# Conditional attention and gated low-rank FFN on one core: part of the first z in float32r, one pair's bias masks on GpSimd, and a new order of loads and VectorE work at the start

## The chip, the cores and the metric

One core of a Trainium2 chip. The metric is the device time of one execution in microseconds (us), as the median of several executions. Beside it there is one profiled execution, from which all rows below come. The engines are TensorE (PE in the rows, PEld its weight loads), VectorE (DVE), ScalarE (ACT), GpSimd (POOL) and SyncE (SP, which only issues transfers). ACTq and SPq are issues of transfers on those engines.

## The reference

For 32 samples x of 64 x 1024 (float32):

```python
h = gelu(embedding @ W0 + b0); h = gelu(h @ W1 + b1)
att = softmax(h @ W2 + b2)                      # 32 x 8
y = einsum('boi,bih->boh', einsum('bk,koi->boi', att, weight), x) + (att @ bias_k)[:, :, None]
Q, K, V = y * sign_q, y * sign_k, y * sign_v    # per head, 4 heads of 256
x = x + where(causal, sigmoid(4 * scale * Q K^T), 0) @ V
c = grouped_conv1d(x, 9 taps) + context + bias
scores = (c @ Wq.T) @ keys.T                    # 64 experts, the best 16 kept
gate = softmax over the best 16
z = c @ A_w.T                                   # 512 = 64 experts x 8
x = x + ((z * gate) @ B_w.T) * 2.0
```

## The kernel before

Two samples make a pair: 128 rows, so there are 16 pairs. Work runs in steps, and every engine has its own written list of it: `step(a, c, f)` does the attention of pair a, the convolution of pair c (one behind) and the FFN of pair f (two behind). Four steps at the start are written out, a loop runs over the middle ones, and two close it. `is_first`, `is_second`, `is_third` and `is_last` are true only in the written-out steps. Engines wait for each other by semaphores; within an engine, and on the transfer queues of SP and of ScalarE, everything goes in the written order.

Precision: a product of float32 operands is either done in float32 directly, or by three passes in the rounded type float32r, high x high, high x low and low x high, where the high part is a rounded copy and the low part is what the rounding left. x_hi, x_lo, m_hi, m_lo, c_hi, c_lo, a_hi, a_lo, b_hi, b_lo, zt_hi and zt_lo are such parts. ScalarE makes most of the high ones. VectorE and GpSimd make the low ones.

The step that the diff touches most is the third: a is the third pair, c the second, f the first. TensorE's order in it is: first z (`z_first(1)`, `z_first(0)`: 16 float32 products of c_sb with a_raw, with the query's turn and the routing product inside the second half), scores, four convolution groups (a group is two float32 products of toep_sb with xg; xg are regrouped rows of x1, brought by eight transfers per pair), the masked scores times the weights wn_sb (`m_product`), the turn of the gated z, four more groups, the attention product (`attn_x`), the first output product in three passes (`out_first`), of which the last needs b_lo.

VectorE's order in it: attention result and residual of the second pair, three `a_low` (remainders of A), two `bias_mask` (`bm`), `router` (expert choice, then the gating `zg` in the same function), `masked` (masked scores `attnT`, then `cprod` and the bias sum `cvec`), half of c_sb, `m_low`, `zt_low`, the other half of c_sb, then four `b_low` two by two, around attention results.

SP issues in it: five xg of the second pair, then the weights wn_sb of the third pair (two transfers), then the weights and the x of the fourth. ScalarE issues the other three xg (`regroup_rest`) and the loads of the third and fourth quarter of B (`b_load`). GpSimd makes kT for the third pair ahead of the step and x_lo in it.

## Time and profile before

| what | value |
|---|---|
| median of 3 runs | 353.96 us (353.87 to 354.0) |
| profiled execution, its own time | 353.48 us |
| its span, first to last instruction | 351.60 us |
| TensorE busy | 98% of the span |
| granted TensorE clock, mean | 1.000 of full speed |

A duration read in the trace belongs to the profiled execution, whose time is 1.88 us over its span and 0.48 us under the median. Matmuls are pipelined and their ends are modelled, so that the starts of a run of matmuls say more than the busy sums.

### The profile page before, as it was taken

Reading aid. Unit: us, or ns where it says so; the run is one execution under the profiler, and the core shown is the slowest. Engines: PE = TensorE matmul, PEld = TensorE weight load, DVE = VectorE, ACT = ScalarE, POOL = GpSimd, SP = SyncE. Lnnn points to the kernel's source line nnn. Section 1 sums busy time; section 2 is a strip of 40 time slices with the busy share of each in tenths; the row PEclk is TensorE's granted clock in tenths of the full one; section 3 lists DMA queues with packets and bytes.
Section 4 is the critical chain, followed back from the end, with each engine's and each line's share of the span. In section 5 each row is a group of like instructions: output and inputs, shape, how many; then the busy total and the mean of one; then the engine's idle time right before and its main releaser. Section 6 shows DMA issues by size and latency. Waiting matters only on the chain.

```text
span 351.6 us, 8063 instructions
## 1 busy us (share of the span) xinstructions
PE 345.4 (98%) x2811; PEld 320.4 (91%) x2811; DVE 229.7 (65%) x635; ACT 84.4 (24%) x169; POOL 110.9 (32%) x84
## 2 busy tenths in 40 slices
PE   7999999999999999999999999999999999999996
PEld 6789889999899999989899998989999898999895
DVE  5878997847565674756568475655847565583543
ACT  5325460402213040221304022130402213030210
POOL 4345027132242413224241322424132242411110
PEclk9999999999999999999999999999999999999999
DMA  6968545324242433414252251424225142502202
GB/s 222 363 181 251 115 152 118 87 82 88 95 77 86 103 82 88 107 58 84 79 111 78 85 111 60 82 74 111 83 86 110 55 87 76 106 5 80 42 30 91
DMA packets 41319, 35.87 MB, mean 102 GB/s; under 512 B 16400, under 2 KB 33368, under 8 KB 41304
## 3 DMA queue, kind: packets, MB, share of 16 engines
q1 hardware_dynamic: 38516, 29.82, 33.4%
q10 hardware_dynamic: 2788, 5.85, 5.0%
q8 instruction: 9, 0.15, 0.2%
q14 instruction: 6, 0.05, 0.1%
HBM read 17.65 MB, written 9.46 MB: 77 GB/s over the span
## 4 chain that ended last, share of the span: by engine, by line
PE 90%; DVE 5%; SPq 1%; DMA 1%; issue 1%; ACT 1%; POOL 0%; ACTq 0%; DVEq 0%; POOLq 0%
PE ps_c L1267 16%; PE ps_y L1206 8%; PE ps_z L1335 7%; PE ps_z L1392 7%; PE ps_z L1391 7%; PE ps_z L1396 7%; PE ps_z L1344 7%; PE ps_z L1336 7%; PE ps_y L1250 6%; PE ps_s L1224 4%; PE ps_s L1235 2%; PE ps_t L1352 2%; SPq L364 1%; DMA xg<-x_sb 1%; DVE a_lo L863 1%
## 5 line engine op out<-in xcount | busy, mean ns | idle before, releaser
L548 POOL TENSOR_TENSOR c_lo<-c_sb,c_hi 128x1024 fp32r<-128x1024 f32 x15 | 36.0, 2399 | 126.6 <-ACT c_hi L729 120.0
L1267 PE MATMUL ps_c<-toep_sb,xg 128*128 128x128 f32 x512 | 64.4, 278 | 0.4 <-DMA xg<-x_sb 0.4
L1267 PEld LDWEIGHTS ps_c<-toep_sb,xg 128*128 128x128 f32 x512 | 59.9, 191 | 1.7 <-DMA xg<-x_sb 0.5
L1335 PE MATMUL ps_z<-a_hi,c_hi 128*128 128x264 f32 x224 | 60.0, 300 | 0.0
L517 POOL TENSOR_TENSOR kT<-yT,qk 128x512 f32<-128x512 f32 (+1 forms) x32 | 32.2, 1027 | 79.0 <-DVE yT L880 79.0
L1336 PE MATMUL ps_z<-a_lo,c_hi 128*128 128x264 f32 x224 | 56.6, 283 | 0.0
L1060 DVE TENSOR_TENSOR o_sb<-ps_z,x_sb 128x512 f32<-128x512 f32 x30 | 20.7, 691 | 49.2 <-PE ps_z L1396 49.2
L1391 PE MATMUL ps_z<-b_hi,zt_hi 128*128 128x512 f32 x112 | 43.7, 390 | 0.0
L1392 PE MATMUL ps_z<-b_lo,zt_hi 128*128 128x512 f32 x112 | 43.7, 390 | 0.0
L1336 PEld LDWEIGHTS ps_z<-a_lo,c_hi 128*128 128x128 f32 x224 | 42.3, 189 | 0.0
L1335 PEld LDWEIGHTS ps_z<-a_hi,c_hi 128*128 128x128 f32 x224 | 42.2, 188 | 0.0
L680 ACT ACTIVATE q_sb<-ps_z 128x16 f32<-128x16 f32 x15 | 2.8, 184 | 124.1 <-PE ps_z L1344 120.2
L1344 PE MATMUL ps_z<-a_hi,c_lo 128*128 128x264 f32 x224 | 31.8, 284 | 0.0
L542 POOL TENSOR_TENSOR x_lo<-x_sb,x_hi 128x1024 fp32r<-128x1024 f32 x13 | 31.0, 2386 | 0.0
L1396 PE MATMUL ps_z<-b_hi,zt_lo 128*128 128x512 f32 x112 | 30.2, 390 | 0.0
L1036 DVE SCALAR_TENSOR_TENSOR r_sb<-ps_y,cvec,vb 128x256 f32<-128x256 f32 x64 | 26.7, 479 | 4.1 <-PE ps_y L1250 3.4
L1344 PEld LDWEIGHTS ps_z<-a_hi,c_lo 128*128 128x128 f32 x224 | 29.2, 188 | 0.0
L1206 PEld LDWEIGHTS ps_y<-wt_sb,x_sb 128*128 128x128 f32 x220 | 27.9, 199 | 1.5 <-issue 0.4
L914 DVE COPY rs<-ps_t 128x64 f32<-128x64 f32 x16 | 3.6, 225 | 38.5 <-PE ps_t L1283 38.4
L1206 PE MATMUL ps_y<-wt_sb,x_sb 128*128 128x128 f32 x220 | 28.2, 283 | 0.3 <-ACT wt_sb L602 0.3
L1396 PEld LDWEIGHTS ps_z<-b_hi,zt_lo 128*128 128x128 f32 x112 | 20.9, 188 | 4.3
L1391 PEld LDWEIGHTS ps_z<-b_hi,zt_hi 128*128 128x128 f32 x112 | 21.1, 188 | 3.8
(192 smaller groups left out, 570.1 us busy)
## 6 DMA issues: line engine op xcount, KB each, us to landing
out<-o_sb SPq DMA_DIRECT2D x31, 256.0 KB, 2.0
xg<-x_sb SPq DMA_DIRECT2D x121, 64.5 KB, 2.5
x_sb<-in_x SPq DMA_DIRECT2D x15, 512.0 KB, 3.5
a_raw<-in_a_t ACTq DMA_DIRECT2D x4, 528.0 KB, 6.4
b_raw<-in_b_t ACTq DMA_DIRECT2D x4, 512.0 KB, 6.1
bias_bc<-bias_d SPq DMA_DIRECT2D x31, 64.0 KB, 3.2
wk<-in_pair_w SPq DMA_DIRECT2D x2, 256.0 KB, 4.6
toep_sb<-in_toep ACTq DMA_DIRECT2D x1, 512.0 KB, 4.1
```

The lines of the kernel that those rows point to most:

```text
L517: return nc.gpsimd.tensor_tensor(kT[:, tiles], yT[:, tiles], qk[:, tiles].unsqueeze(2).to_broadcast([P, count, P]), ALU.mult)
L542: nc.gpsimd.tensor_tensor(x_lo[par][:], x_of(pair)[:], x_hi[par][:].bitcast(F32), ALU.subtract).then_inc(xlo_rdy, 1)
L548: nc.gpsimd.tensor_tensor(c_lo[:], c_sb[:], c_hi[:].bitcast(F32), ALU.subtract).then_inc(clo_rdy, 1)
L1036: nc.vector.scalar_tensor_tensor(out=r_sb[:, h, :], in0=ps_y[h // 2][:, (h % 2) * HD:(h % 2 + 1) * HD], scalar=cvec[:, h:h + 1], in1=vb[:, ...
L1206: last = nc.tensor.matmul(out_k, x_of(pair)[:, h, half * P:(half + 1) * P], wt_sb[par][:], start=True, stop=True)
L1267: last = nc.tensor.matmul(ps_c[j][:, g * P:(g + 1) * P], xg[:, j, g, k:k + M], toep_sb[:, g, k, :], start=(k == 0), stop=(k == 1))
L1335: nc.tensor.matmul(bank, c_hi[:, q, :], a_hi[:, q, cols], start=(q == 0), stop=False)
L1336: nc.tensor.matmul(bank, c_hi[:, q, :], a_lo[:, q, cols], start=False, stop=False)
L1344: last = nc.tensor.matmul(bank, c_lo[:, q, :], a_hi[:, q, cols], start=False, stop=(q == Q - 1))
L1391: nc.tensor.matmul(ps_z[j][:], zt_hi[:, k, :], b_hi[:, k, cols], start=(k == 0), stop=False)
L1392: nc.tensor.matmul(ps_z[j][:], zt_hi[:, k, :], b_lo[:, k, cols], start=False, stop=False)
L1396: last = nc.tensor.matmul(ps_z[j][:], zt_lo[:, k, :], b_hi[:, k, cols], start=False, stop=(k == NT - 1))
```

## The change

- First z: of the 16 float32 products six (two in the first half, four in the second) become three float32r passes each. They stand behind the float32 ones. ScalarE makes half of c_hi for it, GpSimd half of c_lo.
- The bias masks of the third pair go from VectorE to GpSimd (`bias_mask_third`), behind kT and ahead of the half c_lo.
- VectorE's third step: `router` is split, so that masked scores and cprod come ahead of the gating, and the bias sum behind the first half of c_sb.
- ScalarE: the rounding of the third pair's x goes one step earlier. `b_load(2)` and `b_load(3)` go out behind the three xg and ahead of the router's exponential.
- TensorE's third step: two convolution groups go ahead of the turn.
- First step: one of two copies into wn_sb goes to ScalarE, and m_lo is made for two heads at a time with a wait for each.
- Last convolution: three of eight xg transfers go from SP to ScalarE.

```diff
@@ -359,7 +362,7 @@
...
                 for j in range(1 if is_first(pair) else 2):
-                    for g in range(1 if is_second(pair) and j else G):
+                    for g in range(1 if (is_second(pair) or is_last(pair)) and j else G):
                         lo = j * S + g * GC
@@ -535,6 +538,17 @@
...
+            def bias_mask_third():
+
+                pool.wait_ge(bias_in[0], 16)
+                pool.wait_ge(c_step, 4)
+                pool.wait_ge(k_rdy, 6)
+                for j in range(2):
+                    rows = slice(j * S, (j + 1) * S)
+                    pool.wait_ge(bm_rdy, 4 + j)
+                    nc.gpsimd.tensor_tensor(bm[rows], mask_ts[rows], bias_bc[0][rows, j, 0, :],
+                                            ALU.mult).then_inc(bm_rdy, 1)
+
             def x_low(pair):
@@ -559,6 +573,11 @@
...
                     bind_k((1, 0))
+                    bias_mask_third()
+                    pool.wait_ge(bm_rdy, 6)
+                    pool.wait_ge(c0hi_rdy, 1)
+                    nc.gpsimd.tensor_tensor(c_lo[:, 0:Q // 2], c_sb[:, 0:Q // 2], c_hi[:, 0:Q // 2].bitcast(F32),
+                                            ALU.subtract).then_inc(c0lo_rdy, 1)
                 if is_first(f):
@@ -665,8 +684,9 @@
...
-                act.wait_ge(x1_rdy, 4)
-                act.wait_ge(c_mm, 2)
+                n = number(pair)
+                act.wait_ge(x1_rdy, n * 2 + 2)
+                act.wait_ge(c_mm, n * 2)
                 for g in range(1, G):
@@ -738,23 +758,24 @@
...
                     query_out(f)
+                if is_first(f) or is_last(c):
+                    regroup_rest(c)
                 if is_first(f):
-                    regroup_rest(c)
+                    b_load(2)
+                    b_load(3)
                 if f is not None:
                     router_exp(f)
-                if is_first(f):
-                    x_high(a)
                 if a is not None:
...
                     x_third_load()
+                    act.wait_ge(wkc_rdy, 2)
+                    nc.scalar.activation(wn_sb[0][S:P, S:P], wkc[S:P, 1], ACT.Copy).then_inc(wn0_rdy, 1)
                     agg_out(0, 0)
...
                 if is_first(f):
-                    b_load(2)
-                    b_load(3)
                     b_high(0)
@@ -774,6 +795,9 @@
...
                     a_high(3)
+                    act.wait_ge(c_rdy, 2)
+                    nc.scalar.activation(c_hi[:, 0:Q // 2], c_sb[:, 0:Q // 2], ACT.Copy).then_inc(c0hi_rdy, 1)
+                    x_high((1, 0))
                 if is_last(f):
@@ -839,8 +863,7 @@
...
                 dve.wait_ge(wkc_rdy, form + 1)
-                for lo in ((0,), (0, S))[form]:
-                    nc.vector.tensor_copy(dst[0][lo:lo + S, lo:lo + S], wkc[lo:lo + S, form]).then_inc(done, 1)
+                nc.vector.tensor_copy(dst[0][0:S, 0:S], wkc[0:S, form]).then_inc(done, 1)
@@ -936,6 +959,8 @@
...
+            def gated(f):
+                n = number(f)
                 wait(dve, gate_rdy, n + 1)
@@ -958,6 +983,11 @@
...
                                                op0=ALU.add, op1=ALU.mult).then_inc(attn_rdy, 1)
+                if not is_third(pair):
+                    bias_part(pair)
+
+            def bias_part(pair):
+                n = number(pair)
                 if is_first(pair):
@@ -965,7 +995,7 @@
...
                                                op0=ALU.add, op1=ALU.mult).then_inc(c_step, 1)
-                if not is_first(pair):
+                if not is_first(pair) and not is_third(pair):
                     bias_sum(pair)
@@ -1001,11 +1031,14 @@
...
                 wait(dve, ax_mm, n * 2)
-                for j in range(2):
-                    rows = slice(j * S, (j + 1) * S)
-                    nc.vector.tensor_tensor(m_lo[rows, :, rows], ps_s[rows, 0:H * S]
-                                            .rearrange("p (h t) -> p h t", h=H),
-                                            m_hi[rows, :, rows].bitcast(F32), ALU.subtract).then_inc(mlo_rdy, 1)
+                for heads in (((0, 2), (2, H)) if is_first(pair) else ((0, H),)):
+                    hs = slice(*heads)
+                    for j in range(2):
+                        rows = slice(j * S, (j + 1) * S)
+                        nc.vector.tensor_tensor(m_lo[rows, hs, rows], ps_s[rows, heads[0] * S:heads[1] * S]
+                                                .rearrange("p (h t) -> p h t", t=S),
+                                                m_hi[rows, hs, rows].bitcast(F32), ALU.subtract
+                                                ).then_inc(mlo_rdy if heads[1] == H else mlo_first, 1)
@@ -1069,7 +1102,7 @@
...
                         a_low(i)
-                if a is not None and not is_first(a) and not is_second(a):
+                if a is not None and not is_first(a) and not is_second(a) and not is_third(a):
                     bias_mask(a, 0)
@@ -1082,14 +1115,21 @@
...
                     router(f)
+                if is_first(f):
+                    masked(a)
+                    bias_part(a)
+                if f is not None:
+                    gated(f)
                 if is_last(f):
                     final((f[0], 0), 1)
-                if a is not None:
+                if a is not None and not is_first(f):
                     masked(a)
...
                     conv_out(c, 0)
+                if is_first(f):
+                    bias_sum(a)
                 if a is not None:
@@ -1244,7 +1284,9 @@
...
                              (2, 2), (3, 0), (3, 1), (3, 2)):
-                    if (h, i) == (0, 2):
+                    if (h, i) == (0, 2) and is_first(pair):
+                        pe.wait_ge(mlo_first, 2)
+                    if (h, i) == ((2, 2) if is_first(pair) else (0, 2)):
                         wait(pe, mlo_rdy, n * 2 + 2)
@@ -1288,14 +1330,28 @@
...
                 cols = slice(part * ZW, (part + 1) * ZW)
-                for q in range(Q):
+                bank = z_banks((0, 0))[part][:, 0:ZW]
+                split = Q // 4 if part else Q // 2
+                for q in range(split, Q):
                     pe.wait_ge(a_in[q * PIECES // Q], 16)
-                    last = nc.tensor.matmul(z_banks((0, 0))[part][:, 0:ZW], c_sb[:, q, :], a_raw[:, q, cols],
-                                            start=(q == 0), stop=(q == Q - 1))
-                    if part == 0 and q == 1:
+                    nc.tensor.matmul(bank, c_sb[:, q, :], a_raw[:, q, cols], start=(q == split), stop=False)
+                    if part == 0 and q == split + 1:
                         query_turn((0, 0))
-                    if part == 0 and q == 4:
-                        route_product((0, 0))
+                if part == 0:
+                    route_product((0, 0))
+                pe.wait_ge(c0hi_rdy, 1)
+                pe.wait_ge(a_hi_rdy, split // 2)
+                for q in range(split):
+                    nc.tensor.matmul(bank, c_hi[:, q, :], a_hi[:, q, cols], start=False, stop=False)
+                pe.wait_ge(a_lo_pool, 1)
+                for q in range(split):
+                    if q == Q // PIECES:
+                        pe.wait_ge(a_lo_rdy, 1)
+                    nc.tensor.matmul(bank, c_hi[:, q, :], a_lo[:, q, cols], start=False, stop=False)
+                pe.wait_ge(c0lo_rdy, 1)
+                for q in range(split):
+                    last = nc.tensor.matmul(bank, c_lo[:, q, :], a_hi[:, q, cols],
+                                            start=False, stop=(q == split - 1))
                 last.then_inc(z_mm, 1)
@@ -1423,7 +1479,7 @@
...
                     m_product(a)
-                ahead = 2 if is_last(c) else 0
+                ahead = 2 if is_last(c) or is_second(c) else 0
                 if ahead:
...
                 if f is not None and not is_last(f):
```

## Rows read from the trace of the kernel before

**Rows 1.** Page, busy time, share of the span and instructions of each engine.
```profile
PE 345.4 (98%) x2811; PEld 320.4 (91%) x2811; DVE 229.7 (65%) x635; ACT 84.4 (24%) x169; POOL 110.9 (32%) x84
```

**Rows 2.** Chain of waits, 8 to 62 us: start, duration, what.
```profile
38.43 0.12 DVE bm L903
...
38.84 0.23 DVE rs L914
...
43.02 0.67 PE ps_s L1235 x2
...
44.13 1.79 PE ps_c L1267 x16
...
56.72 0.98 PE ps_z L1344 x8
```

**Rows 3.** Timeline, 32 to 56 us: start, duration, instructions, [idle before and its releaser].
```profile
32.13 4.61 PE L1293 MATMUL ps_z<-a_raw,c_sb 128*128 128x264 f32 x20
33.63 1.29 DVE L1048 TENSOR_TENSOR x_sb<-r_sb,x_sb 128x512 f32<-128x512 f32 x2
...
36.58 0.27 PE L1278 MATMUL ps_t<-ident,q_sb 128*16 128x128 f32 x1
...
41.79 0.76 DVE L945 TENSOR_TENSOR zg<-ps_z,gate 128x248 f32<-128x248 f32 x2
...
44.68 0.60 ACT L711 ACTIVATE zt_hi<-ps_t 128x512 fp32r<-128x512 f32 x1
44.68 0.88 DVE L1006 TENSOR_TENSOR m_lo<-ps_s,m_hi 64x256 fp32r<-64x256 f32 x2 [0.42 <-ACT m_hi L704]
...
46.80 2.35 DVE L868 TENSOR_TENSOR b_lo<-b_raw,b_hi 128x1024 fp32r<-128x1024 f32 x2
...
52.26 0.30 PEld L1317 LDWEIGHTS ps_z<-b_lo,zt_hi 128*128 128x128 f32 x2 [0.27 <-DVE b_lo L868]
```

**Rows 4.** Timeline, 12 to 33 us.
```profile
19.47 1.66 DVE L1036 SCALAR_TENSOR_TENSOR r_sb<-ps_y,cvec,vb 128x256 f32<-128x256 f32 x4 [0.73 <-DMA vb<-vb_d]
...
29.55 0.69 DVE L991 TENSOR_TENSOR c_sb<-ps_c,bias_bc 128x512 f32<-128x512 f32 x1 [0.37 <-DMA agg_t<-c_sb]
```

**Rows 5.** Timeline of GpSimd; then lines L903 (near 24) and L1048 (near 54).
```profile
31.24 1.04 POOL L517 TENSOR_TENSOR kT<-yT,qk 128x512 f32<-128x512 f32 x1
...
52.28 2.37 POOL L548 TENSOR_TENSOR c_lo<-c_sb,c_hi 128x1024 fp32r<-128x1024 f32 x1 [6.62 <-DVE b_lo L868]
...
L903 DVE TENSOR_TENSOR bm<-mask_ts,bias_bc x2: 649/810/970, 24.0 to 24.7; 64x64 f32<-64x64 f32 x2
...
L1048 DVE TENSOR_TENSOR x_sb<-r_sb,wk x2: 680/896/1111, 54.1 to 55.1; 128x512 f32<-128x512 f32 x2
```

**Rows 6.** Issues; second weight transfer's landing; queues in 40.5:41, 42.25:44.25, 44.25:45.5.
```profile
36.95 1.89 ACTq L672 DMA_DIRECT2D xg<-x_sb  x3
...
38.56 1.35 SPq L334 DMA_DIRECT2D wn_sb<-agg_n  x2
...
40.88 0.33 ACTq L634 DMA_DIRECT2D b_raw<-in_b_t  x1
...
DMA to landing us min/median/max: 2.5/2.5/2.5
...
q1 hardware_dynamic: 122, 0.02, 24.1%
...
q10 hardware_dynamic: 108, 0.43, 76.4%
q1 hardware_dynamic: 37, 0.01, 1.8%
...
q1 hardware_dynamic: 72, 0.01, 5.8%
```

**Rows 7.** The end: chain of waits, and timeline of TensorE.
```profile
326.61 3.63 DMA xg<-x_sb
...
330.28 0.71 PE L1267 MATMUL ps_c<-toep_sb,xg 128*128 128x128 f32 x4 [0.36 <-DMA xg<-x_sb]
```

Queue q1 is SP's, q10 is ScalarE's. A queue's row gives packets, MB, and the time that its packets took as a share of 16 engines' time. A row of a line gives durations in ns (least, median, most) and the first and last start.

More of the change, by code:

```diff
@@ L239, in adaln_attn_ffn_kernel @@
         mlo_rdy = sem("mlo_rdy")
+        mlo_first = sem("mlo_first")
+        c0hi_rdy = sem("c0hi_rdy")
+        c0lo_rdy = sem("c0lo_rdy")
         xhi_rdy = sem("xhi_rdy")
```

## Prediction

> **What bounds the kernel now.** I read the page's first part, then the chain of waits in order of time, then the timeline of the stretches that the diff touches, then the transfers. TensorE is busy for 98% of the span [rows 1], so in the repeated middle only fewer TensorE cycles would help, and nothing that the loop executes is changed. What can move is the start, up to the first product of the fourth pair at about 53 us, and the end. In the start the chain of waits leaves TensorE: from 33.6 to 43.0 us it runs through VectorE (residual, the three remainders of A, bias mask, router, gating, masked scores) and comes back to TensorE at 43.02, the product of the third pair's scores with its weights [rows 2, 3]. I call the start of that product M; it is 43.02 now. After it two orders run side by side. TensorE goes on to the first output product, and VectorE has to deliver four b_lo pieces for its last pass; TensorE waited 0.27 us for the last of them, at 52.26 [rows 3]. So VectorE's clock, read at the first b_lo (46.80 [rows 3]), sets when the next step starts.
>
> **The sum's base.** The profiled execution took 353.48 us, 1.88 more than its span of 351.60 and 0.48 (0.14%) under the median of 353.96. I add changes of the span to the median.
>
> **First pair: nothing.** One VectorE copy moves to ScalarE and the first m_lo comes in halves; TensorE's attention product can go on some 0.4 us sooner. But the attention result then waits 0.73 us for the vb transfer, and later the first convolution result waits for the agg_t store [rows 4]. None of the transfers is issued sooner by more than 0.15 us. I take 0, and keep 0.15 to both sides.
>
> **First z.** Twenty float32 records lie between 32.13 and 36.58 [rows 3]: 0.222 each, two for a product, 0.445. Eight float32r products take 0.98, 0.122 each [rows 2]; three passes are 0.37. Six parts save 6 x (0.445 - 0.37) = 0.47 us. The scores and four convolution groups behind it then end near 42.1, but the product M needs the masked scores from VectorE; the 0.47 becomes waiting unless VectorE is as early. Of the new operands the c_lo half comes last; it is needed after 6 float32 and 4 float32r products, 32.13 + 2.67 + 0.49 = 35.29.
>
> **GpSimd's new work.** It follows kT, which ends at 31.24 + 1.04 = 32.28 [rows 5]. Two masks of 64x64: no such row on GpSimd; between 0.21 (VectorE) and 1.04 (kT, eight times the columns); I take 0.29, near the small end, as only an eighth of kT's elements are touched. The half c_lo: between 1.04 (kT, same size) and 2.40 (a whole c_lo is 2.37); I take half, 1.20. With 0.05 between instructions the end is 34.21, so TensorE isn't held. VectorE is: its residual comes at 33.63 with both inputs in SBUF [rows 3]. The rows show what happens then: the residual at 54.10, beside a GpSimd c_lo that ended at 54.65, took 1.11 instead of 0.68, and two masks beside kT took 0.65 and 0.97 instead of about 0.22 [rows 5]. It ended 0.56 after GpSimd. Here that gives 34.21 + 0.56 = 34.77 for an end that was 33.63 + 0.68 = 34.31: some 0.45 lost. Ends: 0 (GpSimd done by 33.75) and 1.3 (slow masks, c_lo between the two residuals).
> The Trainium skill says the same as a rule (SBUF — State Buffer, Who interferes with whom): a VectorE instruction with two SBUF inputs and a GpSimd instruction that reads SBUF exclude each other for the whole instruction. By it the 0.45 is paid, without it the middle would come 0.45 sooner; the rows of kT and c_lo side with it.
>
> **VectorE in the third step.** Off: the third pair's masks, 38.84 - 38.43 = 0.41 [rows 2]. On: 0.45. The router starts at 38.88, as before within 0.05. Masked scores and cprod now stand ahead of the gating: masked scores start where the gating did, 41.79 + 0.04 [rows 3], so M could be 41.83 + 0.41 + 0.04 = 42.3, 0.7 sooner. ScalarE's b_high work, which stood ahead of m_hi, begins sooner since its loads are issued sooner, so the 0.42 us that m_lo waited for m_hi [rows 3] goes. First b_lo then: 46.80 + 0.04 - 0.42 = 46.4. Both b_loads ahead of the router's exponential cost about 1.05 us of ScalarE issue (to some 39.75); the exponential, needed near 40.8, is covered.
> The turn now comes behind two convolution groups. From M: product and turn 44.13 - 43.02 = 1.1, groups half of 1.79 = 0.9 [rows 2], zt_hi 0.6, then zt_lo and c_sb 46.80 - 44.68 - 0.88 = 1.2 [rows 3]: first b_lo at about M + 3.8, as before. So it is the later of 46.4 and M + 3.8: M has to be under 42.6 for the whole gain.
>
> **What M waits for next: its weights.** Their two transfers are issued by SP from 38.56 on, behind five xg; the second landed 2.5 after 39.2, at 41.7 [rows 6], 1.3 us of cover. With the residual 0.45 late, xg and weights are issued 0.45 later: 42.15. And two loads of 512 KB now go out ahead of them: ScalarE's last xg ended at 38.84, the query's turn comes 0.16 sooner, so b_load is issued at 38.70 instead of 40.88 [rows 6]. How small transfers of SP fare beside these loads the trace shows later: from 42.25 on, 1.4 after their issue, the loads got 108 packets in 2 us and SP's queue 37, though later weight transfers stood there; 72 more came in the next 1.25 us [rows 6]. So they were through 2.0 to 3.25 us after the loads were in work. In the changed kernel the loads are in work near 40.1, the weights' packets would be through at 42.1 to 43.3, and the landing is some 0.8 behind the packets (41.7, while SP's packets for it fall in the half microsecond before 41.0 [rows 6]): 42.9 to 44.1. Ends: 42.15 (not held) and 44.4. I take M = 43.5, the middle of the held cases. First b_lo: 47.3, 0.5 later than before.
>
> **End.** The last pair's eighth xg was issued at 326.61 and landed 3.63 later; the last convolution group began at 330.28, after a wait of 0.36 for it by the row [rows 7], 0.5 if the modelled end of the record ahead is taken off. With three xg on ScalarE after the query (324 to 325.7), even 3.63 gives 329.3. Late next: zt_lo on VectorE, which is not moved and stands ahead of the last c_sb, and with it c_hi and c_lo of the last z. I take 0.4 gained, between 0.2 (SP's fifth xg late, issues side by side) and 0.5.
>
> **Sum.** 0 + 0.5 - 0.4 = +0.1: 354.1 us. No change within 0.2% (0.7 us), which is about what a measurement of this kernel can tell from no change.
>
> **Rivals.**
> *The weights are not held.* For it: SP's weights came through quickly beside ScalarE's xg, and the loads queue behind those xg on ScalarE's queue, so they may begin only at 40.7. Then M is 42.3, first b_lo 46.4: -0.4 - 0.4, 353.2; if GpSimd is also done before the residual, -0.85 - 0.4, 352.7. Against it: 37 packets in 2 us.
> *The weights are held behind both loads.* M = 44.4 and later, first b_lo 48.2 or later: +1.4 - 0.4, 355.0, up to 356. It decides (slower) from a landing of 44.1 on. For it: the 72 packets that came only after 44.25. Against it: SP's queue did get turns between the two loads.
> On this the Trainium skill (DMA: Bandwidth & Descriptors, Queues, rings and completion order) has each engine go round its queues after a run of some 9 to 17 descriptors. By that the wait would be one load's and not both, 354.1 rather than 355.
> *The z passes do nothing.* If M is set by VectorE or by the weights, as in all three cases, the 0.47 is only waiting time; it would show only if M fell to 42.1.
>
> **Chances.** Held by about one load 0.38 (353.4 to 354.7), not held 0.37, held by both 0.25. Of the first, nearly all is no change; of the second, nearly all faster; of the third, nine tenths slower. Faster 0.37, same 0.40, slower 0.23. The range from 352.6 to 355.1 leaves out the tails of the two rivals; the likeliest case alone has 353.4 to 354.7.
>
> **What would show it.** The start of the third pair's product by its weights: landing near 43.5, and TensorE idle ahead of it with a transfer named. The first residual beside GpSimd's c_lo at about 1.1 us. First z's records with some 0.45 us less, and no wait for c_lo. First b_lo near 47.3. At the end no wait of the last convolution group. I am wrong if M starts at once when the masked scores are there, or if GpSimd's half is done before the residual.

## The result, and the profile after: 3.2 us slower

The changed kernel takes 357.06 us (median of 4 runs, 356.66 to 358.32) against 353.91 us of the kernel before beside it (353.42 to 354.0): ratio 1.0103, 95% interval 1.0085 to 1.012. The prediction was 354.1 us in a range of 352.6 to 355.1, so the changed kernel is slower than its upper end. The profiled execution of the changed kernel took 356.81 us, with a span of 354.8.

The timeline of the third step, by start, duration and what the engine waited for, answers to [rows 3]:

```profile
32.28 2.83 PE L1337 MATMUL ps_z<-a_raw,c_sb 128*128 128x264 f32 x12
...
33.44 1.27 POOL L579 TENSOR_TENSOR c_lo<-c_sb,c_hi 128x512 fp32r<-128x512 f32 x1
33.78 2.08 DVE L1081 TENSOR_TENSOR x_sb<-r_sb,x_sb 128x512 f32<-128x512 f32 x2
...
39.21 1.33 ACTq L653 DMA_DIRECT2D b_raw<-in_b_t  x2
...
39.35 1.15 PE L1264 MATMUL ps_s<-yT,kT 128*64 128x64 f32 x32
...
40.43 2.05 PE L1309 MATMUL ps_c<-toep_sb,xg 128*128 128x128 f32 x16
...
42.11 0.42 DVE L983 SCALAR_TENSOR_TENSOR attnT<-th,mask_st 128x256 f32<-128x256 f32 x1
...
44.88 0.70 PE L1275 MATMUL ps_s<-attnT,wn_sb 128*128 128x256 f32 x2 [2.40 <-DMA wn_sb<-agg_n]
```

Here the reader sees a TensorE that is ahead until 42.48 (its four convolution groups end there) and masked scores that are ready at 42.53, and then a product that starts only at 44.88. The wait of 2.40 us names the weights. The chain of waits, which in the kernel before came to this product over VectorE [rows 2], now comes to it over SP's queue and one transfer:

```profile
33.78 2.10 DVE x_sb L1081 x2
...
39.17 0.55 SPq L337
...
39.77 5.07 DMA wn_sb<-agg_n
44.84 0.04 issue
44.88 0.70 PE ps_s L1275 x2
45.58 1.66 PE ps_c L1309 x8
47.23 0.85 PE ps_t L1408 x4
48.09 1.35 PE ps_c L1309 x8
49.44 1.43 PE ps_y L1292 x12
```

The second weight transfer takes 5.07 us from issue to landing; in the kernel before it was 2.5 [rows 6]. Packets by queue show what it stands beside (q1 is SP's, q10 ScalarE's; packets, MB, share of the time of 16 transfer engines), first from 42 to 43 us, then 43 to 44, then 44 to 45:

```profile
q10 hardware_dynamic: 73, 0.27, 76.7%
q1 hardware_dynamic: 23, 0.01, 2.5%
...
q10 hardware_dynamic: 85, 0.30, 90.3%
q1 hardware_dynamic: 67, 0.01, 6.6%
...
q10 hardware_dynamic: 63, 0.21, 52.3%
q1 hardware_dynamic: 238, 0.08, 46.0%
```

As long as the two loads of B are in work, SP's queue gets 23 and 67 packets in a microsecond; when they run out it gets 238. The landings of the two loads, issued at 39.2 and 40.0, tell more (least, median and most of the two):

```profile
L653 ACTq DMA_DIRECT2D b_raw<-in_b_t x2: 499/646/792, 39.2 to 40.0; - x2
...
DMA to landing us min/median/max: 4.8/5.5/6.2
```

So the first load landed at 44.0 and the second at 46.2; the weights, at 44.84, came in between.

The second loss is in the same chain, one line further down. Eight convolution products take 1.66 and 1.35 us and the turn 0.85; in the kernel before the sixteen took 1.79 [rows 2], so eight some 0.9, and the turn 0.44, by the same chain of waits:

```profile
43.69 0.44 PE ps_t L1352 x4
```

The table by stretches shows why (us, TensorE busy and instructions, granted clock, transfers):

```profile
42.00:44.00 2.00, 0.48 (x5) 1.00 0.88 296
44.00:45.00 1.00, 0.12 (x1) 1.00 0.98 294
45.00:46.00 1.00, 1.00 (x6) 0.76 0.97 372
46.00:47.00 1.00, 1.00 (x6) 0.50 0.39 156
47.00:48.00 1.00, 1.00 (x7) 0.50 0.08 20
48.00:49.00 1.00, 1.00 (x7) 0.54 0.00 0
49.00:50.00 1.00, 1.00 (x11) 1.00 0.00 0
```

TensorE stood still for 2.40 us, up to 44.88. Between 45 and 46, when it was at work again, its granted clock fell to 0.50, the 1.2 GHz level, and it stayed there until 49.

Where the 3.2 us of span lie, by four marks (starts of TensorE's instructions in the timeline; M is the start of the third pair's product by its weights):

| stretch | before | changed | difference |
|---|---|---|---|
| first z starts | 32.13 | 32.28 | +0.15 |
| from there to M | 10.89 | 12.60 | +1.71 |
| M to the fourth pair's first product | 9.81 | 11.33 | +1.52 |
| from there to the last products (L1381, L1437) | 295.37 | 295.14 | -0.23 |

So 1.7 us are lost ahead of M, 1.5 behind it, in this execution. Of the four timed ones three had a mean granted clock of 0.99 to 0.995; the fourth had 1.0 and took 356.66 us, hardly less than the least of the others (356.81).

### The profile page after: what moved, and what is told of

Its sections match the earlier page's. It is cut to its first block, busy times and chain, and to the rows that moved or that the text cites. A ratio compares the mean times of both kernels' runs of the same rounds, so it can differ in the third digit from the quotient of the medians.

```text
span 354.8 us, 8084 instructions
## 1 busy us (share of the span) xinstructions
PE 346.7 (98%) x2817; PEld 322.6 (91%) x2817; DVE 229.8 (65%) x634; ACT 84.7 (24%) x171; POOL 112.8 (32%) x87
## 4 chain that ended last, share of the span: by engine, by line
PE 92%; DMA 2%; SPq 2%; DVE 2%; ACT 1%; issue 0%; POOL 0%; ACTq 0%; DVEq 0%; POOLq 0%
PE ps_c L1309 17%; PE ps_z L1391 8%; PE ps_z L1400 8%; PE ps_z L1392 8%; PE ps_y L1246 7%; PE ps_z L1448 7%; PE ps_z L1447 7%; PE ps_z L1452 7%; PE ps_y L1292 6%; PE ps_s L1264 4%; PE ps_s L1275 2%; PE ps_t L1408 2%; DMA wn_sb<-agg_n 1%; DMA xg<-x_sb 1%; SPq L367 1%; PE ps_t L1325 1%
## 5 line engine op out<-in xcount | busy, mean ns | idle before, releaser
L1309 PE MATMUL ps_c<-toep_sb,xg 128*128 128x128 f32 x512 | 65.5, 282 | 0.3 <-DMA xg<-x_sb 0.3
L1309 PEld LDWEIGHTS ps_c<-toep_sb,xg 128*128 128x128 f32 x512 | 61.2, 195 | 1.5 <-DMA xg<-x_sb 0.4
L1392 PEld LDWEIGHTS ps_z<-a_lo,c_hi 128*128 128x128 f32 x224 | 42.3, 189 | 0.0
```

What stands on the lines that cost most here:

```text
L1309: last = nc.tensor.matmul(ps_c[j][:, g * P:(g + 1) * P], xg[:, j, g, k:k + M], toep_sb[:, g, k, :], start=(k == 0), stop=(k == 1))
L1392: nc.tensor.matmul(bank, c_hi[:, q, :], a_lo[:, q, cols], start=False, stop=False)
```

## The experiments

Ratios are against the kernel before, timed beside each. "Stretch" is the time from the first z's start to the fourth pair's first product, from the profile: 20.70 us before, 23.93 in the changed kernel. It leaves out what happens ahead of the first z, which moves by itself (below).

### e1: the loads 0.7 us later

```diff
-                if is_first(f):
-                    b_load(2)
-                    b_load(3)
                 if f is not None:
                     router_exp(f)
+                if is_first(f):
+                    b_load(2)
+                    b_load(3)
```

> The changed kernel with one swap on ScalarE: the third and fourth b_loads are issued behind the router's exponential instead of ahead of it, some 1.2 us later. First theory (the two loads hold the weights' second transfer, TensorE stands idle for 2.4 us and then runs slow for a while; together 1.9 + 1.6 us): the weights land near 42.3, the third pair's product starts at about 42.6 with the masked scores, no stretch below full clock behind it, span about 351.0, time 352.9 to 353.4. Rival (VectorE's residual 0.8 us late and the new order of gating and masked scores are the cause): no more than 0.5 us comes back, 356.5 or more.

Measured: 355.99 us (354.54 to 357.37, 6 runs), ratio 1.0073 (1.0045 to 1.0102). The loads went out at 39.90, only 0.7 later, and the weights were still held:

```profile
39.94 4.28 DMA wn_sb<-agg_n
...
44.97 0.89 PE ps_c L1309 x8
```

My expectation missed; the move was too small to be a test of the loads. It shows something else. The clock stayed full in this execution after a wait of 1.93 us (0.89 for eight products), and the six runs fall into two kinds: three with a mean granted clock of 1.0 took 354.54, 354.64 and 355.10, three with 0.995 took 356.88, 357.20 and 357.37. The two kinds are 2.4 us apart (means 354.76 and 357.15). That is more than the 1.4 us that e3's profile gives the clock (below), so the slower kind may have waited longer as well, which no profile here shows.

### e2: the kernel before with the early loads alone

```diff
+                if is_first(f):
+                    b_load(2)
+                    b_load(3)
                 if f is not None:
                     router_exp(f)
...
                 if is_first(f):
-                    b_load(2)
-                    b_load(3)
                     b_high(0)
```

> The kernel before, with only the third and fourth b_loads moved ahead of the router's exponential, as in the changed kernel. First theory (the loads alone are the cause): the weights' second transfer is held to 44.3 or later, M 1.3 us or more late, TensorE idle for 1.5 us or more and slow behind it, time 355.5 to 357. Rival (the loads do harm only because VectorE and SP were already late, or not at all): 353.7 to 354.4.

Measured: 354.09 us (353.19 to 355.39, 10 runs), ratio 1.002 (1.0004 to 1.0035), 0.9 us above the 353.20 of the kernel before beside it. By the time this is the rival (353.7 to 354.4); by the profile the hold of the first theory is there, but not the slow stretch behind it. The weights were held as in the changed kernel (4.84 us, M at 44.77), but the stretch grew by 1.0 us only, to 21.69:

```profile
39.89 4.84 DMA wn_sb<-agg_n
```

This kernel's TensorE and VectorE come to M later (masked scores at 43.67), so its TensorE stood idle for 1.31 us only, and none of its ten runs had a clock under 0.999. The early loads do harm by themselves; the rest of the change makes the harm larger, in two ways. From the first z to M it is 11.99 us here and 12.60 in the changed kernel, where the second weight transfer goes out 0.4 later after the first z, behind the longer residual, and is held 0.2 longer. And from M to the fourth pair's first product it is 9.70 against 11.33, since TensorE, which gets to the wait sooner there, stands idle for longer and then has the lower clock; that the longer idle time is why is argued, not shown by this pair alone.

### e3: TensorE kept busy in the wait

```diff
                 else:
+                    if is_third(pair):
+                        pe.wait_ge(gate_rdy, 1)
+                        keep_busy(10)
                     wait(pe, wn_in[par], pair[0] * 32 + 32 * par)
```

> The changed kernel with ten products of a constant (about 0.22 us each, results unused) on TensorE in front of the third pair's product by its weights, so that it is busy while the weights are held. First theory (1.6 us of the loss is TensorE's lower granted clock after its idle 2.4 us): the product still starts near 44.9, the granted clock stays full, time 355.2 to 355.7. Rival (what follows is set by VectorE and ScalarE, whatever TensorE's clock): 356.6 to 357.3.

Measured: 356.71 us (356.48 to 357.76, 4 runs), ratio 1.0097. By the median this fell to the rival. By the trace the clock is shown: full in all four runs, with M later still (45.20):

```profile
42.51 2.40 PE L1173 MATMUL ps_t<-ones 128*128 128x128 f32 x20
...
45.20 0.70 PE L1278 MATMUL ps_s<-attnT,wn_sb 128*128 128x256 f32 x2 [0.30 <-DMA wn_sb<-agg_n]
...
45.74 1.05 PE L1312 MATMUL ps_c<-toep_sb,xg 128*128 128x128 f32 x8
```

From M to the fourth pair's first product it took 9.93 us instead of 11.33: 1.4 us is what the lower clock costs. In this execution most of the gain was lost again: 0.2 in a later first z, 0.1 on the way to M and 0.8 at the end, where the last pair's convolution waited 0.70 us for an xg that took 4.3 us to land. The other three were no faster at full clock, and why is not known. So the times don't confirm the 1.4; the stretch does.

### e4: one load early, one late

```diff
                 if is_first(f):
                     b_load(2)
-                    b_load(3)
...
                 if a is not None:
                     m_out(a)
+                if is_first(f):
+                    b_load(3)
```

> The changed kernel with one b_load ahead of the router's exponential and the other behind the conversions of the third pair's product (m_hi). If the weights wait for one load's worth of transfer: landing near 43.1, M 43.1 to 43.4, idle under 1 us, time 353.6 to 354.3. If any early load holds them to the end of what is queued, landing near 43.0 too, but with both the same 1.7 us for each load. Rival (the hold doesn't depend on how much is loaded but on SP's late issue): M stays at 44.5 or later and the time at 356.5 or more. The fourth b_lo piece may become late, since its load is issued near 44: up to 1 us more in every case.

Measured: 355.92 us (355.18 to 357.03, 4 runs), ratio 1.0071. With one load beside them the weights took 4.12 us, and were issued 0.8 later:

```profile
40.60 4.12 DMA wn_sb<-agg_n
```

The late load cost as well: TensorE waited 0.64 us for the fourth piece of b_hi. M was at 44.77, where the rival (SP's late issue) had it and not near 43.1 to 43.4; the time lies between the two, and e16 below speaks against the rival. From issue to landing the second weight transfer so took 2.5 us in the kernel before, 4.1 with one early load, 4.3 to 5.8 with two. The landings beside those of the loads, from all profiles in which the weights were held (us; "changed, again" is from the second profiles below):

| kernel | first load lands | second load lands | weights land |
|---|---|---|---|
| e1 | 44.1 | 45.6 | 44.2 |
| e2 | 44.2 | 46.2 | 44.7 |
| changed | 44.0 | 46.2 | 44.8 |
| e3 | 45.0 | 46.6 | 45.2 |
| changed, again | 45.2 | 46.5 | 46.7 |
| e4, one load | 44.4 | | 44.7 |

In all but one the weights landed 0.1 to 0.8 us behind the first load and, with two, over 1.3 ahead of the second. That fits how little it helped to take one load away: the first load alone took 4.2 to 5.4 us to land, and my expectation had given it 1.7.

### e16: the loads back at their old place

```diff
-                if is_first(f):
-                    b_load(2)
-                    b_load(3)
                 if f is not None:
                     router_exp(f)
...
                 if is_first(f):
+                    b_load(2)
+                    b_load(3)
                     b_high(0)
```

> The changed kernel with the third and fourth b_loads at their old place, behind the third pair's tanh and ahead of b_high: issued near 41.2, 2 us later than in the changed kernel (e1 moved them by 0.7 only). Weights stay behind the five xg. If the loads hold the weights: second weight transfer lands 2.5 to 3 us after its issue, near 42.4, M 42.5 to 42.9, no stretch below full clock; b_high now stands ahead of m_hi, so up to 0.6 us is lost there; first z to fourth pair's product 20.2 to 20.9 against 20.6 of before and 23.9 of the changed kernel; 353.0 to 354.0. If SP's late issue alone is the cause: M 44 or later and 355.5 or more.

Measured: 353.51 us (352.86 to 356.74, 12 runs) against 353.45: ratio 1.0006 (0.9989 to 1.0024). All of the 3.2 us came back with this one move (one of the twelve runs, 356.74 us, still had a clock of 0.995), although SP issued the weights still later than in the changed kernel (40.05):

```profile
40.05 1.21 SPq L337 DMA_DIRECT2D wn_sb<-agg_n  x2
...
41.14 0.88 ACTq L653 DMA_DIRECT2D b_raw<-in_b_t  x2
...
42.73 0.42 DVE L982 SCALAR_TENSOR_TENSOR attnT<-th,mask_st 128x256 f32<-128x256 f32 x1
...
43.29 0.67 PE L1274 MATMUL ps_s<-attnT,wn_sb 128*128 128x256 f32 x2 [0.23 <-DVE attnT L982]
```

```profile
DMA to landing us min/median/max: 2.1/2.1/2.1
```

Each weight transfer lands 2.1 us after its issue, and the product waits for VectorE again, as in the kernel before. SP's late issue alone as the cause is out. The stretch is 20.32.

### e5, e13, e14: the weights ahead of the xg

```diff
-                if c is not None and not is_first(c):
-                    regroup(c)
                 if is_second(c):
                     sp.wait_ge(scratch_out[1], CH * 16)
                     load_weights(a, 1)
+                if c is not None and not is_first(c):
+                    regroup(c)
```

This is e5. e13 adds e1's edit to it, e14 e16's.

> The changed kernel with one move on SP: the two weight transfers of the third pair are issued ahead of the second pair's five xg, in SP's idle time from about 33 us, instead of behind them at 39.2. The early b_loads stay. First theory (the loss is the held weights and the slow clock behind the wait, nothing else): the weights land near 36, the third pair's product starts at 42.5 to 42.6 with the masked scores, no idle time of TensorE, first b_lo near 46.4, fourth pair's first product near 52.6; span about 351.0, 352.5 to 353.0 against 353.2 to 353.9 of before. Rival (VectorE's residual 0.8 us late, the new order on it, or ScalarE's early loads cost too): 354.0 or more.

> As e5 (weights ahead of the xg on SP), and the two b_loads behind the router's exponential, some 0.7 us later. If e5's slower executions come from xg transfers held by the early loads (e7 showed 0.45 us of that): the stretch stays 19.9 to 20.1 us, the scatter gets smaller, median 352.6 to 353.3 and below before's. If they come from elsewhere: median as e5, 353.6 to 354.2.

> As e5, and the two b_loads at their old place behind the tanh (near 41.2), out of the way of every xg. Held xg as the cause of e5's scatter: smallest scatter of all, but b_high ahead of m_hi costs up to 0.6 us: stretch 20.0 to 20.6 us, median 352.7 to 353.4. Otherwise: median as e5 or above, 353.6 to 354.5.

Measured: e5 353.91 us against 353.58, ratio 1.0019 (0.9996 to 1.0043); e13 353.39 against 353.45, ratio 1.0002 (0.9982 to 1.0022); e14 353.52 against 353.45, ratio 1.0003 (0.9994 to 1.0013). In e5 the early loads stay, the weights go out from 34.07 on, and M is at 42.59 with TensorE busy up to it and a full clock after it:

```profile
34.07 1.17 SPq L337 DMA_DIRECT2D wn_sb<-agg_n  x2
...
35.81 3.17 SPq L367 DMA_DIRECT2D xg<-x_sb  x5
...
42.59 0.67 PE L1275 MATMUL ps_s<-attnT,wn_sb 128*128 128x256 f32 x2
```

The stretch is 19.96 in e5 and 20.02 in e14, 0.6 to 0.7 under the kernel before, as expected; in e13's profile 20.58. The loss of 3.2 us is gone in all three, e5's with the loads still early. Single runs with a clock of 0.99 to 0.995 remain, one of twelve in e5 and two of twelve in e13, of 356.8 to 359.1 us; what happened in them no profile here shows. But no median is below before's by more than e13's 0.06 us, far inside its interval: each lies between the two values that I had expected, and none is the gain that the shorter stretch promised.

### e6, e7: what the z passes and the masks do, with the weights out of the way

e6 makes the first z of float32 products alone, as before, and leaves out the half c_hi and c_lo (first diff, beside z_first as it was before); e7 puts the third pair's masks back on VectorE, ahead of the router (second diff). Both are e5 otherwise.

```diff
-                    act.wait_ge(c_rdy, 2)
-                    nc.scalar.activation(c_hi[:, 0:Q // 2], c_sb[:, 0:Q // 2], ACT.Copy).then_inc(c0hi_rdy, 1)
                     x_high((1, 0))
...
                     bias_mask_third()
-                    pool.wait_ge(bm_rdy, 6)
-                    pool.wait_ge(c0hi_rdy, 1)
-                    nc.gpsimd.tensor_tensor(c_lo[:, 0:Q // 2], c_sb[:, 0:Q // 2], c_hi[:, 0:Q // 2].bitcast(F32),
-                                            ALU.subtract).then_inc(c0lo_rdy, 1)
```

```diff
-                    bias_mask_third()
-                    pool.wait_ge(bm_rdy, 6)
                     pool.wait_ge(c0hi_rdy, 1)
...
-                if a is not None and not is_first(a) and not is_second(a) and not is_third(a):
+                if a is not None and not is_first(a) and not is_second(a):
                     bias_mask(a, 0)
```

> As e5, but the first z is made of float32 products alone, as before, and GpSimd's half c_lo and ScalarE's half c_hi, which only its float32r passes read, are left out. With the weights out of the way the third pair's product starts with the later of TensorE's convolution and VectorE's masked scores. If the passes are worth their 0.47 us of TensorE: convolution done near 42.95, product then, 0.4 us behind e5, 352.9 to 353.4. If what they cost VectorE (residual held by GpSimd's half c_lo, 0.8 us) weighs as much: no slower than e5 within 0.2 us. The residual without that neighbour: 1.3 us for its two halves instead of 2.1.

> As e5, but the third pair's bias masks go back to VectorE ahead of the router, so that GpSimd's half c_lo starts right behind kT at 32.7 and ends near 33.95. The residual then loses 0.2 to 0.3 us instead of 0.8, the masks cost VectorE 0.41: masked scores within 0.15 us of e5, time the same as e5 within 0.3 us. If the residual's loss doesn't come from GpSimd's neighbour: 2.1 us for it as before, and 0.4 us slower than e5.

Measured: e6 353.75 us, ratio 1.0012 (0.9995 to 1.003); e7 353.45 us, ratio 0.9998 (0.9986 to 1.001); both within e5's uncertainty, so the medians don't order the three. VectorE's residual, first of e6, then of e7, beside 1.76 and 1.51 in e5's two profiles, 2.08 in the changed kernel and 1.29 before [rows 3]:

```profile
34.08 1.29 DVE L1075 TENSOR_TENSOR x_sb<-r_sb,x_sb 128x512 f32<-128x512 f32 x2
```

```profile
34.41 1.49 DVE L1079 TENSOR_TENSOR x_sb<-r_sb,x_sb 128x512 f32<-128x512 f32 x2
...
43.92 0.97 PEld L1307 LDWEIGHTS ps_c<-toep_sb,xg 128*128 128x128 f32 x8 [0.45 <-DMA xg<-x_sb]
```

The masks alone hold the residual by nothing, the half c_lo alone by 0.2, both in a row by 0.2 to 0.5 in e5 and 0.8 in the changed kernel. What decides is how long GpSimd's half c_lo still runs when the residual starts: in all eleven profiles that have it the residual's end lies 1.14 to 1.16 us behind the end of the half c_lo. From the first z to M, e6 took 10.52 us and e5 10.07: without the weights' wait the z passes are worth 0.45 us, the 0.47 of the prediction. e7's last row shows the next transfer that comes late beside the early loads: SP's xg.

### e8 and e15: the end alone, the weights' place alone

e8 is the kernel before with the change's three xg of the last pair on ScalarE; e15 is the kernel before with e5's move (its diff).

```diff
-                    for g in range(1 if is_second(pair) and j else G):
+                    for g in range(1 if (is_second(pair) or is_last(pair)) and j else G):
...
-                if is_first(f):
+                if is_first(f) or is_last(c):
                     regroup_rest(c)
```

> The kernel before with the end of the change alone: three of the last pair's xg on ScalarE's queue. No wait of the last convolution group; 0.35 to 0.4 us off, ratio about 0.999. Rival (the wait moves to an earlier xg, since two queues now share the transfer engines): no change or up to 0.5 us slower.

> Control: the kernel before with only the weights moved ahead of the xg on SP. There the product waits for VectorE's masked scores and not for its weights, so nothing should change: ratio within 0.1% of 1. If SP's wait for the stored weights holds its xg back in some executions, the time goes up by 0.3 us or more, and that is e5's scatter.

Measured: e8 353.59 us (11 runs) against 353.58, ratio 1.0 (0.9989 to 1.001); e15 353.71 against 353.45, ratio 1.0013 (1.0 to 1.0025). In e8's profile no convolution waits at the end and from the fourth pair's first product to the end it is 294.96 us, 0.4 under before's 295.37. The timed median doesn't show it. e15 was to change nothing and is 0 to 0.25% slower, with a stretch of 20.61 that isn't longer; if that is real, it is part of what e5 lacks, and its place isn't in the profile.

### Four second profiles

The kernel before, the changed one, e5 and e8 once more, with no edit.

> The kernel before once more, for a second profile: how far do the start of the first z (32.13 in the first profile) and the wait of the last convolution group (0.36) move from one execution to the next, with nothing changed? If the start scatters by itself: first z anywhere between 32.1 and 32.9, and from there to the fourth pair's first product 20.7 to 20.9 us as in the first profile. If 32.13 is typical of this kernel, the later starts seen in the experiments come from the change.

> The changed kernel once more: from the first z's start to the fourth pair's first product 24.1 us if TensorE's clock falls again behind the wait for the weights, near 22.7 if not; the wait itself 1.9 to 2.5 us in either case.

> The kernel of e5 once more: its profiled execution was its fastest (352.86 of 352.9 to 355.0). If the scatter lies ahead of the change: the same 20.1 us from the first z's start to the fourth pair's first product, and a first z that starts later or earlier. If it lies in the changed stretch: more than 20.6 us there, and the row that waits names what for.

> The kernel of e8 once more: the end was 0.47 us shorter than before's in its first profile, the median no shorter. If two queues side by side make one xg land late in some executions, as in e3 (4.3 us instead of 2.5): a wait for xg between 328 and 332 in this profile or none and 0.4 us gained again.

Measured, one execution each, in the order above: 353.65, 358.53, 353.42 and 353.73 us.

| kernel | first z, two profiles | stretch, two profiles | from the stretch's end to the last products |
|---|---|---|---|
| before | 32.13, 32.33 | 20.70, 20.58 | 295.37, 295.53 |
| changed | 32.28, 33.03 | 23.93, 25.02 | 295.14, 295.01 |
| e5 | 32.52, 33.06 | 19.96, 19.90 | 295.00, 295.10 |
| e8 | 32.71, 32.76 | 20.58, 20.58 | 294.96, 294.98 |

The stretches repeat within 0.12 us, except that of the changed kernel, in which the wait itself differs: 2.40 and, in the second profile, 3.50 us.

```profile
PE ps_s L1275 <- DMA wn_sb<-agg_n: 3.5, 1, 3.5
```

The weights took 5.84 us to land there:

```profile
40.84 5.84 DMA wn_sb<-agg_n
```

That wait is outside the 1.9 to 2.5 I expected. The clock fell again (M to the fourth pair's first product 11.33 both times). The start of the first z scatters over 32.13 to 33.06 in these eight, more than any gain that the experiments look for.

## Why the prediction was wrong, step by step

- **First pair, 0.** First z 0.15 later in the first profile, which is within its own bound and within the scatter: this can't be told from nothing.
- **First z, 0.47 saved.** Right in size: from its start to the scores 7.07 us instead of 7.54, c_lo not waited for. I called it "only waiting". That left out that it makes the wait for M longer, and the clock fell behind the two longest waits for M that were traced (2.40 and 3.50 us).
- **GpSimd's new work, 0.45 lost on the residual.** Right in mechanism, the term was too small: GpSimd ended at 34.71 instead of 34.21 (it began 0.3 later, and masks and half c_lo together took 0.2 longer), and the residual took 2.08 instead of 1.29, 0.8 us. The first of its two instructions took 1.48 and so ended 0.55 after GpSimd, as the sum had it (0.56). The rule of the Trainium skill cited there (SBUF — State Buffer, Who interferes with whom) has VectorE's instruction shut out for as long as GpSimd's lasts; the rows agree with it: 1.29 with the masks done before the residual starts (e6), 1.49 with the half c_lo ending soon after (e7), 2.08 here, and always the same distance between the two ends.
- **VectorE's third step.** Masked scores at 42.11 to 42.53, so M could have been at 42.6; the prediction had 42.3. The early loads on ScalarE were covered, as predicted: the exponential waited for nothing that VectorE then lacked.
- **The weights, M = 43.5.** This is the step that failed: "I take M = 43.5, the middle of the held cases". It was 44.88, behind the upper end of 44.4. I had the weights' issue right (39.65 by the sum, 39.77 measured). The loads went out at 39.21 and not at 38.70, which is 0.5 of the 1.4. The rest is the hold, which was too small a term. The sum has the loads in work 1.4 us after their issue and the landing 0.8 behind the packets; worked out in the same way (an estimate), the weights' packets were through some 3.4 us after the loads were in work, and not 2.0 to 3.25. I had read a share for SP's queue beside the loads that it got only when the first one was nearly through. By its landing, over 44.1, the case is the rival "held behind both loads", which had 0.25 and a price of 355.0 to 356. Its name doesn't fit: the weights came in 0.8 us behind the first load and 1.4 ahead of the second, and behind both only in the second profile.
From the Trainium skill's rule there (DMA: Bandwidth & Descriptors, Queues, rings and completion order) I had concluded that the wait would be one load's and not both. In four of the five profiles with two loads in the table under e4 the landings fit that; that it would give 354.1 us doesn't follow, as the first load took 4.2 to 5.4 us.
- **First b_lo at M + 3.8.** It came at 50.18, M + 5.3. The prediction's working behind M took TensorE's durations as those of before. No step and no rival had the granted clock in it. With the clock full it is M + 3.9 (e1, e3, e16), so the fall is the missing 1.4 us, and one reason why even that rival's price was too low.
- **End, 0.4 gained.** The wait of the last group is gone. From the fourth pair's first product to the end the four profiles without the edit (before twice, e2, e15) take 295.33 to 295.53 us, 295.44 on average; the fourteen with it 294.90 to 295.98, 295.19 on average. So some 0.25 of the 0.4 came, since now and then another xg is late (295.98 in e3). By the time of e8 alone it can't be told from nothing.

Shown: the two early loads are the cause (e16 takes back that move alone and the loss is gone), by the weights' transfer (e5 brings the weights in ahead and the loss is gone too, with the loads still early). In the profile the loss has two parts, 1.7 us up to M and 1.4 from the clock behind it (e3's stretch). The whole times settle the second part less well: the runs at full clock are 2.4 us faster than the others in e1 and 1.2 in e4, but the changed kernel's one (356.66) and e3's four (356.48 to 357.76) are hardly faster or no faster than the changed kernel's rest. Not settled: why e5, e14 and e8, in whose profiles stretch and end together are 0.5 to 1.1 us shorter than before's, are no faster in the median. Their first z starts later than before's in all profiles, but kernels whose code ahead of it is unchanged start it anywhere from 32.13 to 32.78, so that neither the change nor chance can be named as the reason. No version here is shown to be faster than the kernel before.

## What to carry to other kernels

Before a large load is moved ahead, list the small transfers on other queues that will then be issued beside it, and who waits for them: their latency is to be taken as the whole passage of the load ahead until a trace shows better (here 4.2 to 5.4 us for 512 KB). Where TensorE would stand still for a couple of microseconds at the end of such a wait, price the slower products behind it as well; here, in the profile, they cost almost as much as the later start. A small transfer whose data have long been ready belongs ahead of the others on its queue.

## What was not expected of the hardware

- After 2.40 and 3.50 us of standing still TensorE's granted clock went to 0.50 for some 3 us, while it was already at work again. After 1.31 (e2), 1.93 (e1) and 2.11 us (e4) it stayed full in the profiled executions; other executions of e1 and e4, whose waits weren't traced, had a mean of 0.995. With the idle time filled it stayed full (e3, four of four).
- A 16 KB transfer took 2.1 to 2.5 us from issue to landing without loads beside it and up to 5.84 beside two loads of 512 KB on another queue. Mostly it landed just behind the first of the two, and one load held it nearly as long.
- The residual's time depends on what GpSimd does in that microsecond: 1.29 to 2.25 us for the same two instructions, always ending 1.15 us behind GpSimd's half c_lo where the two overlap.
